# Two mixed slots among the last fold units, the other two near the end, in the expert stage of a gated attention block

## The chip, the cores and the metric

The kernel runs on one core of one Trainium2 chip. The metric is device time in microseconds (us) for one execution. TensorE is called PE here, its weight load PEld, VectorE DVE, ScalarE ACT, GpSimd POOL, and SyncE SP; an engine name with a q is that engine's own instruction queue.

## The reference, cut to what matters

```python
x = x + tanh(g_xattn) * attention(ctx, layernorm(x))       # 2048 rows of 256
xt = layernorm(x)                                          # 2048 x 256
idx = argmax(xt @ gate_w + gate_b, axis=-1)                # one of 8 experts for each row
all_out = einsum('td,edh->teh', xt, expert_w) + expert_b   # H = 512
sel = the row idx of all_out
x = x + tanh(g_ffn) * (sel @ out_w + out_b)                # back to 256 columns
```

Each of 2048 rows picks one of 8 experts. No nonlinearity stands between the expert's matrix and the output matrix, so the two can be multiplied into one 256 x 256 matrix for each expert.

## The kernel before

After the attention the kernel works on the expert part, and only the end of it, from about 178 us on, is touched by the change. Four things run there side by side.

**Fold units.** The product of an expert's matrix and the output matrix is made in 16 units, two for each expert (`NU` = 16, unit n belongs to expert n // 2). For unit n, PE runs 12 matmuls (`fold_products`, L1103), ACT copies the result as a 16 bit high part (`fold_hi_copy`, L563), and DVE makes the low part (`fold_lo_part`, L768).

**Sorting.** POOL has written the 2048 rows, sorted by expert, into `sorted_rows` in DRAM with 16 indirect DMAs. SP waits for all of them, then loads 19 slots of 128 rows back in turn (L344 reads the row number, L345 issues the load).

**Slots.** Four of the 19 slots are mixed: mixed slot s holds rows of the experts 2s and 2s + 1, and its product has 512 columns, 256 for each of the two. The other 15, called pure here, hold rows of one expert that is known only at run time; their products have 256 columns. `turns` is the order in which the slots are worked on; n counts places in this order, and all buffers go by n. For each n the steps are:

- `slot_norm(n)` normalises the slot's rows, on ACT for even n (L589) and on DVE for odd n (L942)
- `slot_transposes(n)` on PE (L1240, two transposes), into one of two PSUM banks
- `slot_hi(n)` on ACT (L596) and `slot_lo(n)` on DVE (L947) split the transposed rows into two 16 bit parts
- `slot_bias(n)` (L1253, one matmul) and `slot_products(n)` (L1262, six matmuls) on PE, into one of two other banks; the bias waits for the sum of slot n - 2
- `slot_sum(n)` on DVE adds the result to the rows: one instruction for a pure slot (L965), two for a mixed one (L959, L962)

**Evictions.** POOL sends each finished slot to the output with one indirect DMA (L493), in the order of `turns`. It waits for the sum of place n (`o_done`), then issues the DMA. The kernel ends when all 19 have landed.

All engines run their instructions in the order written out by hand in the blocks `scalar`, `vector` and `tensor`. Before, the first mixed slot is at place 0, the 14 next places are pure, and the three other mixed slots are at places 15 to 17. PE runs the folds 14 and 15 with the transposes of the places 0 and 1 between them, then place 0; from place 1 on it first waits until all 16 fold units have both parts.

Of the kernel before, what the change touches and what calls it, by code (L numbers as in the profile page):

```python
# [38 lines left out]
def bass_flamingo_gated_block(  # L39
# [12 lines left out]
    out: bass.AP,  # L52
):
    _, T, D = x.shape
    S = ctx_rows.shape[1]
    NE, H, _ = expert_wt.shape
# [9 lines left out]
    KD = D // P  # L66
# [3 lines left out]
    NU = NE * KD  # L70
# [5 lines left out]
    NP = NE // 2  # L76
    NR = NT - 1
    NSL = NP + NR
# [17 lines left out]
    with ExitStack() as stack:  # L96
# [132 lines left out]
        def sems(text):  # L229
            return [sem(name) for name in text.split()]  # L230
# [6 lines left out]
        ctx_loaded, small_loaded, ow_loaded, bias_loaded, bias_spread = sems(  # L237
            "ctx_loaded small_loaded ow_loaded bias_loaded bias_spread")
# [14 lines left out]
        wT_scaled, wT_hi_done, wT_lo_done, fold_ready, fold_hi_done, fold_lo_done = sems(  # L253
            "wT_scaled wT_hi_done wT_lo_done fold_ready fold_hi_done fold_lo_done")
# [22 lines left out]

        NG = NT // 2

        turns = [0] + list(range(NP, NSL - 1)) + list(range(1, NP)) + [NSL - 1]  # L280

        def weights(n, part):

            return wT[:, n, part, :, :] if below(n, WU) else wT_late[part][:, :, bass.ds((n - WU) * P, P)]
# [212 lines left out]
        def _(act):  # L497
# [16 lines left out]
            def group_high(n):  # L514
                src, (hi, _) = group_io(n)
                act.wait_ge(tr_ready, n + 1)
                nc.scalar.activation(hi, src, ACT.Copy).then_inc(tr_hi_done, 1)
# [42 lines left out]
            def fold_hi_copy(n):  # L560
                e, k = n // KD, n % KD
                act.wait_ge(fold_ready, n + 1)
                nc.scalar.activation(fold_hi[:, k, e * O:(e + 1) * O], ps[:, FOLD_BANKS[n % 4], 0:O], ACT.Copy,  # L563
                                     scale=gscale[:, 1:2]).then_inc(fold_hi_done, 1)

            def y2T_out(i, b):
                act.wait_ge(y2T_ready, i + 1)
                if not below(i, 2):
                    act.wait_ge(logits_ready, i - 1)
                nc.scalar.activation(y2T[:, b, 0, :, :], ps[:, T_BANKS[0], 0:D].rearrange("p (k t) -> p k t", k=KD),  # L570
                                     ACT.Copy).then_inc(y2T_hi_done, 1)
# [11 lines left out]
            def slot_norm(n):  # L583

                s = turns[n]
                act.wait_ge(slot_loaded[s], 16)
                if n >= 4:
                    act.wait_ge(zT_ready, n - 3)
                nc.scalar.activation(y2[:, n % 4, :], srt[:, s, 0:D], ACT.Identity, bias=srt[:, s, R_NMR:R_NMR + 1],  # L589
                                     scale=srt[:, s, R_RS:R_RS + 1]).then_inc(z_act, 1)  # L590

            def slot_hi(n):
                act.wait_ge(zT_ready, n + 1)
                if n >= 4:
                    act.wait_ge(o_ready, n - 3)
                nc.scalar.activation(y2T[:, n % 4, 0, :, :], ps[:, T_BANKS[n % 2], 0:D].rearrange("p (k t) -> p k t", k=KD),  # L596
                                     ACT.Copy).then_inc(zT_hi_done, 1)
# [22 lines left out]
            for n in range(3):  # L620
                fold_hi_copy(n)
            y2T_out(NT - 1, 1)
            for n in range(3, NU - 3):
                fold_hi_copy(n)
            slot_norm(0)
            fold_hi_copy(NU - 3)
            slot_hi(0)
            fold_hi_copy(NU - 2)
            slot_norm(2)
            slot_hi(1)  # L630
            fold_hi_copy(NU - 1)
            slot_norm(4)
            for n in range(2, NSL):
                slot_hi(n)
                if n % 2 and n + 3 < NSL:
                    slot_norm(n + 3)

        @block.vector
        def _(dve):
# [124 lines left out]
            def fold_lo_part(n):  # L764
                e, k = n // KD, n % KD
                dve.wait_ge(fold_hi_done, n + 1)
                w = slice(e * O, (e + 1) * O)
                nc.vector.scalar_tensor_tensor(out=fold_lo[:, k, w], in0=ps[:, FOLD_BANKS[n % 4], 0:O], scalar=gscale[:, 1:2],  # L768
                                               in1=fold_hi[:, k, w], op0=ALU.mult, op1=ALU.subtract).then_inc(fold_lo_done, 1)
# [166 lines left out]
            def slot_norm(n):  # L936

                s = turns[n]
                dve.wait_ge(slot_loaded[s], 16)
                if n >= 4:  # L940
                    dve.wait_ge(zT_ready, n - 3)
                nc.vector.tensor_scalar(y2[:, n % 4, :], srt[:, s, 0:D], srt[:, s, R_RS:R_RS + 1], srt[:, s, R_NMR:R_NMR + 1],  # L942
                                        ALU.mult, ALU.add).then_inc(z_dve, 1)

            def slot_lo(n):
                dve.wait_ge(zT_hi_done, n + 1)
                nc.vector.tensor_tensor(y2T[:, n % 4, 1, :, :], ps[:, T_BANKS[n % 2], 0:D].rearrange("p (k t) -> p k t", k=KD),  # L947
                                        y2T[:, n % 4, 0, :, :], ALU.subtract).then_inc(zT_lo_done, 1)
# [48 lines left out]
            fold_lo_part(3)  # L997
            fold_lo_part(4)
            route()
            for n in range(11, NU - 3):  # L1000
                fold_lo_part(n)
            slot_norm(1)
            fold_lo_part(NU - 3)
            slot_lo(0)
            fold_lo_part(NU - 2)
            slot_norm(3)
            slot_lo(1)
            fold_lo_part(NU - 1)
            for n in range(2, NSL):
                slot_lo(n)  # L1010
                slot_sum(n - 2)
                if n % 2 == 0 and n + 3 < NSL:
                    slot_norm(n + 3)
# [4 lines left out]
        def _(pe):  # L1018
# [77 lines left out]
            def fold_products(n):  # L1096
                pe.wait_ge(wT_lo_done, n + 1)
                if n >= 4:
                    pe.wait_ge(fold_lo_done, n - 3)
                m = 0  # L1100
                for c in range(KH):
                    for part, other in ((0, ow_hi), (0, ow_lo), (1, ow_hi)):
                        ins = nc.tensor.matmul(ps[:, FOLD_BANKS[n % 4], 0:O], weights(n, part)[:, c, :], other[:, c, :],  # L1103
                                               start=m == 0, stop=m == 3 * KH - 1)
                        m += 1
                ins.then_inc(fold_ready, 1)
# [55 lines left out]
            def counts():  # L1162
                pe.wait_ge(seen_ready, NT)
                nc.tensor.matmul(count_ps, ones16[:, :], seen[:, NT, :], start=True, stop=True).then_inc(counts_ready, 1)
# [64 lines left out]
            fold_products(5)  # L1229
            ranks(NT - 1)  # L1230
            counts()
            for n in range(6, NU - 2):
                fold_products(n)

            def slot_transposes(n):
                pe.wait_ge(z_dve if n % 2 else z_act, n // 2 + 1)
                if n >= 2:
                    pe.wait_ge(zT_lo_done, n - 1)
                for k in range(KD):
                    ins = nc.tensor.transpose(ps[:, T_BANKS[n % 2], k * P:(k + 1) * P], y2[:, n % 4, k * P:(k + 1) * P], ident[:, :])  # L1240
                ins.then_inc(zT_ready, 1)

            def slot_columns(n):
                if turns[n] < NP:
                    return slice(2 * turns[n] * O, 2 * (turns[n] + 1) * O)
                r = turns[n] - NP
                return bass.ds(((ids[r // GROUP] >> (ID_BITS * (r % GROUP))) & (NE - 1)) * O, O)

            def slot_bias(n):
                if n >= 2:  # L1250
                    pe.wait_ge(o_done, n - 1)
                w = 2 * O if turns[n] < NP else O
                nc.tensor.matmul(ps[:, O_BANKS[n % 2], 0:w], ones16[:, :], bias2[:, slot_columns(n)], start=True, stop=False)  # L1253

            def slot_products(n):
# [4 lines left out]
                for k in range(KD):  # L1260
# [4 lines left out]
                ins.then_inc(o_ready, 1)  # L1265

            slot_transposes(0)
            fold_products(NU - 2)
            slot_transposes(1)
            fold_products(NU - 1)  # L1270
            pe.wait_ge(slot_ids_ready, 1)
            ids = [nc.tensor.value_load(slot_ids[0:1, g:g + 1], min_val=0, max_val=(1 << ID_BITS * GROUP) - 1)
                   for g in range(WORDS)]
            pe.wait_ge(bias_spread, 48)
            pe.wait_ge(fold_hi_done, 2 * KD)
            pe.wait_ge(fold_lo_done, 2 * KD)
            for n in range(NSL):
                if n == 1:
                    pe.wait_ge(fold_hi_done, NU)
                    pe.wait_ge(fold_lo_done, NU)  # L1280
                slot_bias(n)
                if n + 2 < NSL:
                    slot_transposes(n + 2)
                slot_products(n)

# [33 lines left out]
```

## Time and profile before

| what | value |
|---|---|
| time, median of 3 runs | 219.65 us (219.64 to 219.75) |
| the profiled execution: its own time | 219.72 us |
| its span, from the first to the last instruction | 218.0 us |
| what lies around the span | 1.72 us |
| mean granted clock of PE | 0.995 |
| busy over the span: PE, DVE, POOL, ACT | 92%, 75%, 70%, 52% |
| the 19 evictions on POOL | 18.9 us busy, 993 ns each |
| the slot loads on SP | 19 of 129.5 KB, 2.1 us each from issue to landing (median) |

Times of instructions are microseconds from the start of the span. A matmul's row has its start and a modelled duration; matmuls overlap, so the time that one takes on the engine is read from the start of the next. The same holds for ACT and DVE, where the next start can lie up to 0.1 us before the end that the row shows. The end of an eviction's row on POOL isn't the landing of its data.

### The profile page before, as it was taken

The page shows a single profiled execution, that of the slowest core. Times are in us where ns is not written, and L with a number is a line of the kernel's source. Part 1 is how long each engine was busy: PE and PEld are TensorE (multiplying, and loading weights), DVE is VectorE, ACT ScalarE, POOL GpSimd, SP SyncE. Part 2 cuts the span into 40 slices and gives each one's busy share as a digit, 9 for nine tenths or more (in the row PEclk, how much of TensorE's full clock was granted, in tenths as well). Part 3 has the DMA queues.
Part 4 walks back from the last instruction along what each step waited for, and adds up shares of the span by engine and source line. Part 5 has one row for each costly group of instructions (what it writes and reads, how often), then busy time and mean ns, then how long its engine had stood idle before and what let it go on. Part 6 is the DMA issues. An engine that isn't in the chain of part 4 may idle for free.

```text
span 218.0 us, 5190 instructions
## 1 busy us (share of the span) xinstructions
PE 201.4 (92%) x1546; PEld 144.5 (66%) x1546; DVE 163.4 (75%) x523; ACT 113.0 (52%) x174; POOL 153.3 (70%) x200
## 2 busy tenths in 40 slices
PE   1999989999999999989999999999999999996980
PEld 1995434444443444778888979889999889685730
DVE  1699676989899998986887867677686895785860
ACT  2256595878778777855433334433344334653500
POOL 2357958989999866792969867888777820077773
PEclk9999999999999999999999999999999999999997
DMA  5999999991000050010024031331302313466321
GB/s 163 373 322 342 319 309 295 299 309 45 0 0 0 12 180 0 3 55 7 0 101 124 24 124 38 134 105 40 122 24 85 107 58 103 118 186 207 105 90 48
DMA packets 24700, 27.11 MB, mean 124 GB/s; under 512 B 2644, under 2 KB 23080, under 8 KB 24682
## 3 DMA queue, kind: packets, MB, share of 16 engines
q1 hardware_dynamic: 22730, 22.40, 34.7%
q0 software_dynamic: 1680, 4.22, 5.4%
q10 hardware_dynamic: 272, 0.26, 0.5%
q8 instruction: 10, 0.16, 0.3%
q14 instruction: 8, 0.07, 0.1%
HBM read 12.65 MB, written 13.76 MB: 121 GB/s over the span
## 4 chain that ended last, share of the span: by engine, by line
PE 57%; DVE 14%; POOL 8%; issue 6%; SPq 5%; DMA 4%; ACT 3%; POOLq 1%; DVEq 0%; ACTq 0%
PE ps L1044 21%; PE ps L1127 21%; PE ps L1068 4%; PE ps L1103 4%; SPq L344 3%; SPq L345 2%; DMA p_lo<-sorted_rows 2%; DVE smax L719 2%; PE ps L1262 2%; ACT prob L537 2%; DMA xr<-in_x_dram 2%; PE ps L1031 2%; POOL p_lo L397 2%; PE ps L1137 2%; POOL out_dram L493 1%
## 5 line engine op out<-in xcount | busy, mean ns | idle before, releaser
L1127 PE MATMUL ps<-cT_hi,p_hi 128*128 128x256 f16 x208 | 56.1, 272 | 0.8 <-DVE p_lo L761 0.8
L1127 PE MATMUL ps<-cT_hi,p_lo 128*128 128x256 f16 x194 | 52.8, 272 | 0.0
L1127 PE MATMUL ps<-cT_lo,p_hi 128*128 128x256 f16 x194 | 52.8, 272 | 0.0
L537 ACT ACTIVATE prob<-ps,nbias 128x2048 f32<-128x2048 f32 (+1 forms) x13 | 25.6, 1968 | 16.2 <-DVE nbias L722 12.7
L472 POOL TENSOR_SCALAR stage<-stage 128x512 f32<-128x512 f32 x16 | 23.9, 1495 | 13.9 <-ACT p_hi L557 7.9
L493 POOL DMA_INDIRECT out_dram<-p_lo x19 | 18.9, 993 | 19.9 <-DVE p_lo L962 14.7
L719 DVE TENSOR_REDUCE smax<-ps 128x2048 f32 (+2 forms) x12 | 27.5, 2291 | 5.2 <-PE ps L1044 5.1
L1044 PE MATMUL ps<-yT_hi,cT_hi 128*128 128x512 f16 (+1 forms) x104 | 28.7, 379 | 1.4 <-ACT prob L537 1.0
L1044 PE MATMUL ps<-yT_hi,cT_lo 128*128 128x512 f16 (+1 forms) x104 | 28.6, 379 | 0.0
L1044 PE MATMUL ps<-yT_lo,cT_hi 128*128 128x512 f16 (+1 forms) x104 | 28.6, 379 | 0.0
L540 ACT ACTIVATE p_hi<-prob 128x2048 f32 (+2 forms) x13 | 24.8, 1911 | 1.3
L1127 PEld LDWEIGHTS ps<-cT_hi,p_hi 128*128 128x128 f16 (+1 forms) x208 | 20.3, 98 | 3.7 <-DVE p_lo L761 1.1
L393 POOL CAST cT_hi<-ctxn 128x256 f16<-128x256 f32 (+1 forms) x12 | 16.0, 1332 | 9.1 <-DVE ctxn L731 9.1
L734 DVE TENSOR_TENSOR p_lo<-prob,p_hi 128x1536 f32 (+1 forms) x12 | 21.0, 1754 | 0.0
L1127 PEld LDWEIGHTS ps<-cT_hi,p_lo 128*128 128x128 f16 (+1 forms) x194 | 18.9, 98 | 2.3
L1127 PEld LDWEIGHTS ps<-cT_lo,p_hi 128*128 128x128 f16 (+1 forms) x194 | 18.9, 98 | 2.0
L1044 PEld LDWEIGHTS ps<-yT_hi,cT_hi 128*128 (+2 forms) x104 | 9.6, 99 | 15.2 <-issue 5.6
L575 ACT ACTIVATE bsd<-bstat,eps 128x1 f32<-128x1 f32 x16 | 4.7, 295 | 28.3 <-DVE bstat L839 28.3
L480 POOL DMA_INDIRECT sorted_rows<-xr,place x16 | 16.5, 1032 | 2.9 <-issue 2.9
L1044 PEld LDWEIGHTS ps<-yT_hi,cT_lo 128*128 (+2 forms) x104 | 10.3, 99 | 12.2
L1044 PEld LDWEIGHTS ps<-yT_lo,cT_hi 128*128 (+2 forms) x104 | 10.3, 99 | 11.7
L1262 PE MATMUL ps<-yT_hi,ctx 128*128 (+1 forms) x76 | 17.7, 295 | 0.0
(180 smaller groups left out, 458.1 us busy)
## 6 DMA issues: line engine op xcount, KB each, us to landing
sorted_rows<-empty SPq DMA_DIRECT2D x4, 2201.5 KB, 21.7
stage<-in_L_ffn_expert_w_t_dram SPq DMA_DIRECT2D x8, 512.0 KB, 4.1
p_lo<-sorted_rows SPq DMA_DIRECT2D x19, 129.5 KB, 2.1
xr<-in_x_dram SPq DMA_DIRECT2D x3, 512.0 KB, 6.4
ctx<-in_ctx_dram SPq DMA_DIRECT2D x1, 1536.0 KB
stage<-in_ctx_t_dram SPq DMA_DIRECT2D x1, 768.0 KB, 8.8
stage<-in_ctx_t_dram SPq DMA_DIRECT2D x1, 577.0 KB, 9.7
xr<-in_x_dram SPq DMA_DIRECT2D x2, 256.0 KB, 4.1
```

The lines of the kernel that those rows point to most:

```text
L393: nc.gpsimd.tensor_copy(hi, ctxn[0:r, :]).then_inc(ctxn_hi_done, 1)
L472: nc.gpsimd.tensor_scalar(unit, unit, W_SCALE, None, ALU.mult).then_inc(wT_scaled, 1)
L480: nc.gpsimd.indirect_dma_start(sorted_rows, bass.IndirectOffsetOnAxis(ap=place[:, i:i + 1], axis=0), xr[:, i, :], None).then_inc(sorted_ou ...
L493: nc.gpsimd.indirect_dma_start(out_rows, bass.IndirectOffsetOnAxis(ap=srt_id[:, s, R_ID:R_ID + 1], axis=0), srt[:, s, 0:D], None, bounds_c ...
L537: nc.scalar.activation(prob[0:r, b, :], ps[0:r, 4 * b:4 * b + 4, :].rearrange("p a c -> p (a c)"), ACT.Exp, bias=nbias[0:r, bass.ds(j, 1)] ...
L540: nc.scalar.activation(p_hi[0:r, bass.ds(j, 1), :].rearrange("p a t -> p (a t)"), prob[0:r, b, :], ACT.Copy).then_inc(p_hi_ready, 1)
L719: nc.vector.tensor_reduce(smax[0:r, c], ps[0:r, 4 * b:4 * b + 4, :].rearrange("p a c -> p (a c)"), AX_X, ALU.max).then_inc(smax_done, 1)
L734: nc.vector.tensor_tensor(p_lo[0:r, c, 0:POOL_T].rearrange("p a t -> p (a t)"), prob[0:r, b, 0:POOL_T], p_hi[0:r, c, 0:POOL_T].rearrange(" ...
L1044: ins = nc.tensor.matmul(ps[0:r, 4 * b + c, :], w, other[:, k, c * BANK:(c + 1) * BANK], start=first, stop=last)
L1068: nc.tensor.transpose(ps[:, 5, c * P:(c + 1) * P], ident[:, :], ident[:, :])
L1127: ins = nc.tensor.matmul(ps[:, C_BANKS[b], 0:D], left[0:right.shape[0], j, bass.ds(i * P, P)], right, start=j == 0 and m == 0, stop=j == N ...
L1262: ins = nc.tensor.matmul(ps[:, O_BANKS[n % 2], 0:w], y2T[:, n % 4, part, k, :], other[:, k, columns], start=False, stop=m == 3 * KD - 1)
```

## The change

The order of the slots becomes: mixed slot 0, mixed slot 1, the 14 pure slots 4 to 17, mixed slots 2 and 3, and pure slot 18. So places 0 and 1 are mixed, 2 to 15 pure, 16 and 17 mixed, 18 pure. The products of the places 0 and 1 need only the first eight fold units; they go between the folds 13, 14 and 15 on PE, and the wait for all 16 units stands ahead of the products of place 2. The normalisations go one fold unit up, the splits and the sums of the places 0 to 2 follow.

```diff
-        turns = [0] + list(range(NP, NSL - 1)) + list(range(1, NP)) + [NSL - 1]
+        turns = [0, 1] + list(range(NP, NSL - 1)) + list(range(2, NP)) + [NSL - 1]
...
@@ ScalarE
-            for n in range(3, NU - 3):
+            for n in range(3, NU - 4):
                 fold_hi_copy(n)
             slot_norm(0)
+            fold_hi_copy(NU - 4)
+            slot_hi(0)
+            slot_norm(2)
             fold_hi_copy(NU - 3)
-            slot_hi(0)
+            slot_hi(1)
             fold_hi_copy(NU - 2)
-            slot_norm(2)
-            slot_hi(1)
+            slot_hi(2)
+            slot_norm(4)
             fold_hi_copy(NU - 1)
-            slot_norm(4)
-            for n in range(2, NSL):
+            for n in range(3, NSL):
                 slot_hi(n)
                 if n % 2 and n + 3 < NSL:
                     slot_norm(n + 3)
@@ VectorE
-            for n in range(11, NU - 3):
+            for n in range(11, NU - 4):
                 fold_lo_part(n)
             slot_norm(1)
+            fold_lo_part(NU - 4)
+            slot_lo(0)
+            slot_norm(3)
             fold_lo_part(NU - 3)
-            slot_lo(0)
+            slot_lo(1)
+            slot_sum(0)
             fold_lo_part(NU - 2)
-            slot_norm(3)
-            slot_lo(1)
+            slot_lo(2)
+            slot_sum(1)
             fold_lo_part(NU - 1)
-            for n in range(2, NSL):
+            slot_lo(3)
+            slot_norm(5)
+            for n in range(4, NSL):
                 slot_lo(n)
                 slot_sum(n - 2)
                 if n % 2 == 0 and n + 3 < NSL:
@@ TensorE
-            for n in range(6, NU - 2):
+            for n in range(6, NU - 3):
                 fold_products(n)
...
             slot_transposes(0)
+            fold_products(NU - 3)
+            slot_transposes(1)
+            pe.wait_ge(bias_spread, 48)
+            pe.wait_ge(fold_hi_done, 4 * KD)
+            pe.wait_ge(fold_lo_done, 4 * KD)
+            slot_bias(0)
+            slot_products(0)
             fold_products(NU - 2)
-            slot_transposes(1)
+            slot_transposes(2)
+            slot_bias(1)
+            slot_products(1)
             fold_products(NU - 1)
             pe.wait_ge(slot_ids_ready, 1)
             ids = [nc.tensor.value_load(slot_ids[0:1, g:g + 1], min_val=0, max_val=(1 << ID_BITS * GROUP) - 1)
                    for g in range(WORDS)]
-            pe.wait_ge(bias_spread, 48)
-            pe.wait_ge(fold_hi_done, 2 * KD)
-            pe.wait_ge(fold_lo_done, 2 * KD)
-            for n in range(NSL):
-                if n == 1:
+            for n in range(2, NSL):
+                slot_bias(n)
+                if n == 2:
+                    slot_transposes(3)
+                    slot_transposes(4)
                     pe.wait_ge(fold_hi_done, NU)
                     pe.wait_ge(fold_lo_done, NU)
-                slot_bias(n)
-                if n + 2 < NSL:
+                elif n + 2 < NSL:
                     slot_transposes(n + 2)
                 slot_products(n)
```

## Rows read from the trace of the kernel before

**Rows 1.** Timeline of POOL: start, duration, instruction; in brackets idle time before and releaser.

```profile
190.47 1.00 POOL L493 DMA_INDIRECT out_dram<-p_lo  x1 [14.38 <-DVE p_lo L962]
191.78 0.99 POOL L493 DMA_INDIRECT out_dram<-p_lo  x1 [0.30 <-DVE p_lo L965]
193.07 0.98 POOL L493 DMA_INDIRECT out_dram<-p_lo  x1 [0.30 <-DVE p_lo L965]
...
200.81 0.98 POOL L493 DMA_INDIRECT out_dram<-p_lo  x1 [0.30 <-issue]
...
213.83 0.98 POOL L493 DMA_INDIRECT out_dram<-p_lo  x1 [0.30 <-issue]
```

**Rows 2.** Timeline of DVE, from the last folds to the last mixed sum.

```profile
184.38 0.48 DVE L768 SCALAR_TENSOR_TENSOR yT_lo<-ps,gscale,yT_hi 128x256 f16<-128x256 f32 x1 [0.51 <-ACT yT_hi L563]
184.78 0.41 DVE L947 TENSOR_TENSOR ctx<-ps,ctx 128x256 f16<-128x256 f32 x1
...
187.43 0.48 DVE L768 SCALAR_TENSOR_TENSOR yT_lo<-ps,gscale,yT_hi 128x256 f16<-128x256 f32 x1 [0.34 <-ACT yT_hi L563]
...
188.66 0.48 DVE L959 SCALAR_TENSOR_TENSOR p_lo<-ps,share,p_lo 128x256 f32<-128x256 f32 x1
189.18 0.48 DVE L962 SCALAR_TENSOR_TENSOR p_lo<-ps,share,p_lo 128x256 f32<-128x256 f32 x1
...
191.34 0.42 DVE L965 SCALAR_TENSOR_TENSOR p_lo<-ps,p_lo 128x256 f32<-128x256 f32 x1
...
199.53 0.42 DVE L965 SCALAR_TENSOR_TENSOR p_lo<-ps,p_lo 128x256 f32<-128x256 f32 x1
...
211.21 0.48 DVE L962 SCALAR_TENSOR_TENSOR p_lo<-ps,share,p_lo 128x256 f32<-128x256 f32 x1
```

**Rows 3.** The chain that ended last: loads on SP's queue, and one load until its landing.

```profile
179.73 0.37 SPq L345
...
183.07 0.33 SPq L345
...
193.36 4.90 DMA p_lo<-sorted_rows
```

**Rows 4.** DMA issues of the page: KB each, median us from issue to landing.

```profile
p_lo<-sorted_rows SPq DMA_DIRECT2D x19, 129.5 KB, 2.1
```

**Rows 5.** Timeline of PE, from fold 13 to the products of place 2.

```profile
182.36 0.27 PE L1103 MATMUL ps<-ow_hi,p_hi 128*128 128x256 f16 x1
...
183.67 0.38 PE L1240 MATMUL ps<-ident,ctx 128*128 128x128 f32 x2
183.89 0.27 PE L1103 MATMUL ps<-ow_hi,p_hi 128*128 128x256 f16 x1
...
186.62 0.27 PE L1103 MATMUL ps<-ow_hi,p_lo 128*128 128x256 f16 x1
186.73 0.38 PE L1253 MATMUL ps<-p_hi,ones 128*128 128x512 f16 x1
186.94 0.38 PE L1240 MATMUL ps<-ident,ctx 128*128 128x128 f32 x2
187.16 0.38 PE L1262 MATMUL ps<-yT_hi,ctx 128*128 128x512 f16 x1
...
188.46 0.27 PE L1253 MATMUL ps<-p_hi,ones 128*128 x1
188.56 0.38 PE L1240 MATMUL ps<-ident,ctx 128*128 128x128 f32 x2
188.78 0.27 PE L1262 MATMUL ps<-yT_hi,ctx 128*128 x1
...
190.00 0.28 PE L1253 MATMUL ps<-p_hi,ones 128*128 x1 [0.40 <-DVE p_lo L962]
...
190.92 0.27 PE L1262 MATMUL ps<-yT_hi,ctx 128*128 x1
```

**Rows 6.** Timeline of ACT: the normalisation of place 0.

```profile
182.93 0.59 ACT L589 ACTIVATE ctx<-p_lo 128x256 f32<-128x256 f32 x1
```

## The prediction

> **What bounds the kernel now.** I read the page first: PE is the busiest engine over the whole span, but the change touches only the last 36 us, so I went on to the timelines of that stretch, engine by engine. POOL's is the one that decides. The 19 evictions start at 190.47, 191.78, 193.07 and so on to 213.83 [rows 1]: 18 steps in 23.36 us, 1.298 us each, and the idle time before each is 0.30 us, which is only the gap that this kind of instruction leaves. So from the first eviction to the last POOL is never short of a finished slot, and the end of the kernel is the start of the first eviction plus 18 steps plus a fixed rest: 4.15 us to the end of the span at 218.0, and 1.72 us around it, 219.72 in all.
>
> The first eviction follows the sum of place 0, which ends at 189.18 + 0.48 = 189.66 [rows 2], by 0.81 us. Two later places are almost as tight. One load needed 4.90 us to land, at 198.26 [rows 3], where the median is 2.1 [rows 4]; behind it the sum of place 8 ends at 199.95 [rows 2], and with 0.81 us the eviction could start at 200.76. It started at 200.81 [rows 1]. The mixed sum of place 17 ends at 211.69 [rows 2], plus 0.81 is 212.50; that eviction starts one step before the last, at 212.54. So three points bind within 0.1 us of each other: the first sum, the late load, and the end of PE's work. Starting the first eviction sooner gains only as far as the others allow. And every place between must keep up, which is where I expect this change to lose.
>
> **PE's order, step by step.** No instruction is added; only a pure and a mixed slot change places in the order, so PE's total stays. What matters is when place 2, now the first pure one, is ready. The sizes from [rows 5]: a fold 1.31 us (182.36 to 183.67), a pair of transposes 0.22 (183.67 to 183.89), a mixed bias 0.21 (186.73 to 186.94), six mixed products 1.30 (187.16 to 188.46), a pure bias 0.10 (188.46 to 188.56), and pure products 0.11 apart, like those of a fold.
>
> After the change the transposes of place 0 stand ahead of fold 13, which began at 182.36. Their rows come with the first load: issued at 179.73, landed 2.1 us later [rows 3, 4], so 181.83. ACT's normalisation takes 0.59 [rows 6], to 182.42. PE's wake-up after a wait lies between nothing and 0.34 us, the time from the first sum's end at 189.66 to the bias behind it at 190.00 [rows 2, 5]; that bias has to work out a run-time address first and a transpose does not, so I take 0.15. The transposes start at 182.57, and all folds behind them lose 0.21 us.
>
> From there: transposes to 182.79, fold 13 to 184.10, transposes of place 1 to 184.32, bias and products of place 0 (1.51) to 185.83, fold 14 to 187.14, transposes of place 2 to 187.36, place 1 (1.51) to 188.87, fold 15 to 190.18. Then the bias of place 2 and two pairs of transposes, to 190.72. Here the moved wait stands. Before, fold 15's last matmul issued at 186.62, so PE was free at 186.73, and its low part was done at 187.43 + 0.48 = 187.91 [rows 2, 5]: 1.18 us. Place 0 lay over that time, 1.73 us of static work, so the wait cost nothing. After the change place 0 and place 1 are used up, and only 0.54 us of work covers the 1.18. The low part is done at 191.36; the products have run-time addresses, so I take the 0.34 us wake-up, and they start at 191.70. The sixth starts 0.55 later, at 192.25; its row lasts 0.27 and, as between the products and the first sum (188.66), some 0.04 us pass: the sum of place 2 starts at 192.56 and ends 0.42 later, at 192.98.
>
> Before, place 2's sum ended at 191.34 + 0.42 = 191.76 [rows 2]. So it is 1.22 us later: a second mixed slot in place of a pure one ahead of it, 0.21 us for the transposes that wait, and about 1 us of bare wait at the last fold, against the 0.56 us by which place 2's bias had waited for the first sum.
>
> **What the others do.** ACT and DVE have the same instructions in another order. DVE's normalisation of place 3 now stands ahead of the low part of fold 13 and waits for the fourth load, issued at 183.07, landed about 185.17 [rows 3, 4]. That low part and the split of place 1 queue behind it: three steps of at most 0.48 [rows 2], to 186.6. PE wants the split only at 187.36, so this costs nothing, with 0.7 us to spare. The sum of place 0 follows, two steps and 1.00 us, to 187.6, and the first eviction starts at 188.4, about 2 us earlier than now. The sum of place 1 ends at about 190.07 and its eviction starts at 190.88, 0.9 us earlier. SP's queue is past none of this: the loads go out at the same rate and sizes, in the new order. No DMA is moved past another.
>
> **The sum.** The third eviction needs the sum at 192.98 and POOL's 0.81: 193.79, where it started at 193.07 before (it had 0.50 us of slack against its own sum). From here 16 steps follow as before, if every later sum is in time. Pure slots take PE about 1.0 us, less than a step of 1.298. The late load gives place 8's sum at 199.95, and it is now wanted only at 193.79 + 6 x 1.298 - 0.81 = 200.77. Behind it PE has one mixed slot less, 0.65 us. So POOL stays busy to the end, and the end moves by 193.79 - 193.07 = 0.72 us. The first two evictions are gained, and the gain is handed back as idle time of POOL ahead of the second and third.
>
> The profiled execution would take 219.72 + 0.72 = 220.44; it lay 0.07 above the median of the runs, so I say 220.4, 0.3% slower.
>
> **Bounds of the unknown.** POOL's 0.81 was seen after a long idle time; after a short one it could be as little as the gap of 0.30 [rows 1]. With that, and no wake-up on PE at either wait (0.15 and 0.34 less), the third eviction is at 192.79 and the end 0.28 us earlier than now: 219.4. I take the 0.81, because this case too is a POOL that has run dry. Above, the first wake-up may be 0.34, and the run-time address, which PE's own queue used to work out under place 0, may show with another wake-up of 0.34: 0.53 more, 220.9.
>
> The Trainium skill bears on the largest of these. "DMA: Bandwidth & Descriptors", section "Anatomy of one DMA — SWDGE (gpsimd) path", puts the dispatch by the sequencer at about 50 ns. By that the third eviction would start at 193.03 and the time would be unchanged, 219.6. The trace speaks against it with the 0.81 us, but for one idle start only.
>
> **Rivals.**
> - *POOL restarts quickly* (no change). If an eviction follows its sum by 0.30 us when POOL was idle only briefly, the third starts at 193.28 and the end moves by 0.21: 219.9. For it: every busy start shows 0.30. Against it: the only idle start shows 0.81. Chance 0.20. The rule of the skill above belongs to this case.
> - *The early start carries through* (faster). Then evictions run unbroken from 188.4, and nothing but the two other bounds holds them: with the late load, 0.05 us is gained; if that load lands at the median this time, the shorter end of PE gives 0.65, so 219.0. It decides once place 2's sum ends more than 0.44 us ahead of 192.26, the latest end that keeps the old start; that is 191.82. PE's listed work alone, from 182.36 without any wait, would let the sum end at 191.79. So both waits must vanish, and one of them is ACT's and DVE's 1.18 us. Chance 0.08.
> - *An early load is late* (much slower). DVE stands at place 3's normalisation. If the fourth load takes 4.9 instead of 2.1 us, the split of place 1 ends near 189.4 instead of 186.6, place 1 loses 2 us on PE, and the time is 222.4. For it: one load of 19 did this. Against it: it came with evictions running, and here none are. Chance 0.05.
> - The forecast, 0.3% slower: chance 0.67.
>
> **Numbers.** A difference of 0.2%, 0.44 us, is about what a measurement of this kernel can tell from no change. Of the forecast's 0.67 I give 0.05 to ends below that. Faster 0.08; within 0.2% 0.20 + 0.05 = 0.25; slower 0.62 + 0.05 = 0.67. The range reaches down to the lower bound and a little beyond, 219.3, and up past the upper one, 221.1; the late load and most of the faster case lie outside.
>
> **What would show it.** Right: evictions 0 and 1 some 2 and 1 us earlier, POOL idle ahead of the second and third for well over 0.30 us, then 16 unbroken steps; PE idle for about 1 us between the transposes of place 4 and the first pure products; place 2's sum near 193.0. Wrong: a third eviction before 193.1, an eviction that follows its sum by much less than 0.8 us after a short idle time, or gaps on POOL later than the third. If PE shows no wait at the last fold, the step that fails is the 1.18 us; if place 0 is much later than 185.8, it is the first load or the wake-up.

## The result, and the profile after

The changed kernel takes 220.25 us (220.17 to 220.63, ten runs), the kernel before, measured beside it, 219.74. The ratio is 1.0024, with a 95% interval of 1.0014 to 1.0033: slower by about 0.5 us. The forecast was 220.4, slower by 0.7 us or 0.3%.

The profiled execution has a span of 218.6 us, 0.6 more than before. POOL's timeline shows where they are; it answers to [rows 1].

```profile
187.98 1.00 POOL L493 DMA_INDIRECT out_dram<-p_lo  x1 [11.85 <-DVE p_lo L964]
190.91 0.99 POOL L493 DMA_INDIRECT out_dram<-p_lo  x1 [1.93 <-DVE p_lo L964]
193.67 0.98 POOL L493 DMA_INDIRECT out_dram<-p_lo  x1 [1.77 <-DVE p_lo L967]
194.95 0.98 POOL L493 DMA_INDIRECT out_dram<-p_lo  x1 [0.30 <-issue]
...
201.40 1.11 POOL L493 DMA_INDIRECT out_dram<-p_lo  x1 [0.31 <-DVE p_lo L967]
...
214.43 0.98 POOL L493 DMA_INDIRECT out_dram<-p_lo  x1 [0.30 <-issue]
```

The first eviction starts 2.49 us earlier, the second 0.87 us earlier, the third 0.60 us later. Ahead of the second and the third POOL stands idle for 1.93 and 1.77 us, and the row names who ended it: a sum on DVE (L964 and L967 are the lines 962 and 965 of before). From the third on the gap is 0.30 us again, and 16 steps of (214.43 - 193.67) / 16 = 1.298 us in the mean follow. So the last eviction is late by what the third one was, 0.60 us. The mean hides one thing: the steps take 1.28 to 1.30 us, but one, behind the row of 1.11 us, takes 1.42. The kernel before has one such step too, of 1.41 us:

```profile
202.10 1.11 POOL L493 DMA_INDIRECT out_dram<-p_lo  x1 [0.31 <-DVE p_lo L965]
```

So the two ends compare; the profiles of several runs below have no such step, and end about 0.1 us sooner for it.

PE's timeline from fold 13 to the first pure products answers to [rows 5]; PE's lines are now eight higher.

```profile
182.54 0.44 PE L1248 MATMUL ps<-ident,ctx 128*128 128x128 f32 x2
182.82 0.27 PE L1111 MATMUL ps<-ow_hi,p_hi 128*128 128x256 f16 x1
...
185.85 0.27 PE L1111 MATMUL ps<-ow_hi,p_hi 128*128 128x256 f16 x1
...
188.89 0.27 PE L1111 MATMUL ps<-ow_hi,p_hi 128*128 128x256 f16 x1
...
190.20 0.27 PE L1261 MATMUL ps<-p_hi,ones 128*128 x1
190.31 0.60 PE L1248 MATMUL ps<-ident,ctx 128*128 128x128 f32 x4
191.59 0.27 PE L1270 MATMUL ps<-yT_hi,ctx 128*128 x1 [0.68 <-ACT yT_hi L563]
...
192.14 0.27 PE L1270 MATMUL ps<-yT_hi,ctx 128*128 x1
```

Place 0 ends at 185.85 and place 1 at 188.89, where the folds 14 and 15 begin. Behind the transposes of the places 3 and 4 PE has nothing to do for 0.68 us, until the parts of fold 15 are there. The view names ACT's high part as the releaser; the wait asks for both parts, and DVE's low part, below, ends last.

DVE's timeline answers to [rows 2].

```profile
186.17 0.47 DVE L961 SCALAR_TENSOR_TENSOR p_lo<-ps,share,p_lo 128x256 f32<-128x256 f32 x1
186.68 0.48 DVE L964 SCALAR_TENSOR_TENSOR p_lo<-ps,share,p_lo 128x256 f32<-128x256 f32 x1
...
189.61 0.48 DVE L964 SCALAR_TENSOR_TENSOR p_lo<-ps,share,p_lo 128x256 f32<-128x256 f32 x1
190.91 0.48 DVE L770 SCALAR_TENSOR_TENSOR yT_lo<-ps,gscale,yT_hi 128x256 f16<-128x256 f32 x1 [0.81 <-ACT yT_hi L563]
191.31 0.41 DVE L949 TENSOR_TENSOR ctx<-ps,ctx 128x256 f16<-128x256 f32 x1
191.64 0.41 DVE L944 TENSOR_SCALAR ctx<-p_lo 128x256 f32<-128x256 f32 x1
191.96 0.42 DVE L949 TENSOR_TENSOR ctx<-ps,ctx 128x256 f16<-128x256 f32 x1
192.45 0.42 DVE L967 SCALAR_TENSOR_TENSOR p_lo<-ps,p_lo 128x256 f32<-128x256 f32 x1
```

Three sums end at 187.16, 190.09 and 192.87; the evictions start 0.82, 0.82 and 0.80 us later. The last low part ends at 191.39, and the first product starts 0.20 us behind it. Between it and the sum of place 2 DVE does three other things: the split of place 3, the normalisation of place 5, the split of place 4. They end at 192.38, only just ahead of the sum. That mattered in the experiments.

### The profile page after: what moved, and what is told of

It reads as the page before. It is cut to its first block, busy times and chain, and to the rows that moved or that the text cites. A ratio compares the mean times of both kernels' runs of the same rounds, so it can differ in the third digit from the quotient of the medians.

```text
span 218.6 us, 5190 instructions
## 1 busy us (share of the span) xinstructions
PE 201.0 (92%) x1546; PEld 143.2 (66%) x1546; DVE 163.5 (75%) x523; ACT 113.1 (52%) x174; POOL 153.2 (70%) x200
## 4 chain that ended last, share of the span: by engine, by line
PE 64%; DVE 14%; POOL 8%; ACT 4%; issue 4%; DMA 2%; POOLq 1%; DVEq 0%; SPq 0%; ACTq 0%
PE ps L1052 21%; PE ps L1135 20%; PE ps L1111 10%; PE ps L1270 6%; PE ps L1248 2%; DVE smax L721 2%; DMA xr<-in_x_dram 2%; ACT prob L537 2%; POOL p_lo L397 2%; PE ps L1145 2%; POOL out_dram L493 1%; PE ps L1039 1%; PE ps L1261 1%; DVE stat L655 1%; POOL cT_hi L393 1%
```

## The experiments

The theory: the end is the third eviction plus 16 steps, and the third eviction is late because the first pure slot finds the last fold's parts uncovered, with two mixed slots used up ahead of it. Rivals: the second mixed slot at the start costs all of it, wherever it stands; any slot put among the folds costs it; and, left from the prediction, an early first eviction can carry through if something else gives way. Each kernel was timed beside the kernel before, whose medians in the three sessions were 219.80, 219.72 and 219.82 us.

**The wait taken away.** Both parts of unit 15 come from the bank of unit 13, as soon as that is there, so the kernel leaves out the true weights of that unit:

```diff
+                source = n if n < NU - 1 else NU - 3
-                act.wait_ge(fold_ready, n + 1)
+                act.wait_ge(fold_ready, source + 1)
+                if n == NU - 1:
+                    act.wait_ge(fold_lo_done, NU - 2)
... ACT and DVE then read ps[:, FOLD_BANKS[source % 4], 0:O]
```

> The changed kernel, but both parts of fold unit 15 are made from the bank of unit 13 (so the last expert's second half is that of another unit); the matmuls of unit 15 still run, and the wait for all 16 units is met before PE comes to it. If the bare wait of 0.68 us at the last fold is what makes place 2 late, its products start near 190.8 in place of 191.59. If nothing else holds the sum, the third eviction moves from 193.67 to about 193.0 and the time from 220.25 to about 219.6. If a second chain lies close behind (ACT's normalisation of place 6 and split of place 4, then DVE's split of place 4, all ahead of the sum of place 2), only about 0.25 us are gained: 220.0. If the second mixed slot ahead of place 2 is the whole cost and the wait lies beside it, the time stays at 220.25.

It took 220.11 us, ratio 1.0010 (0.9994 to 1.0025). PE's and DVE's timelines of this run:

```profile
190.44 0.60 PE L1251 MATMUL ps<-ident,ctx 128*128 128x128 f32 x4
190.87 0.27 PE L1273 MATMUL ps<-yT_hi,ctx 128*128 x1
```

```profile
191.27 0.42 DVE L952 TENSOR_TENSOR ctx<-ps,ctx 128x256 f16<-128x256 f32 x1 [0.66 <-ACT ctx L599]
191.61 0.52 DVE L947 TENSOR_SCALAR ctx<-p_lo 128x256 f32<-128x256 f32 x1
192.06 0.40 DVE L952 TENSOR_TENSOR ctx<-ps,ctx 128x256 f16<-128x256 f32 x1
192.38 0.41 DVE L970 SCALAR_TENSOR_TENSOR p_lo<-ps,p_lo 128x256 f32<-128x256 f32 x1
```

The wait is gone, the products start at 190.87 in place of 191.59. But the sum of place 2 starts at 192.38, hardly sooner than the 192.45 of the changed kernel, because DVE does three steps ahead of it: the split of place 3, which waits 0.66 us for ACT, the normalisation of place 5, and the split of place 4. So the second of the three cases is the one that the rows show, with about 0.14 us gained in place of 0.25: two chains lie side by side, and taking one away shows the other. By the times alone, whose interval reaches no difference from the kernel before, the case wouldn't be decided.

**The sum put ahead of that split**, on top of the edit above:

```diff
             slot_norm(5)
+            slot_sum(2)
             for n in range(4, NSL):
                 slot_lo(n)
-                slot_sum(n - 2)
+                if n > 4:
+                    slot_sum(n - 2)
```

> As the run before, and DVE does the sum of place 2 ahead of the split of place 4. If the bare wait is the main cost and the split the second chain, the third eviction starts near 192.9 and the time is 219.5, that is 0.7 us under the changed kernel and a little under the kernel before. If the split ahead of the sum costs nothing, this run equals the one before. If the wait isn't the cost, 220.25.

219.94 us, ratio 1.0011 (1.0000 to 1.0023), so 0.3 us under the changed kernel where 0.7 were expected. The sum starts at 191.87:

```profile
189.95 0.47 DVE L773 SCALAR_TENSOR_TENSOR yT_lo<-ps,gscale,yT_hi 128x256 f16<-128x256 f32 x1
191.09 0.42 DVE L952 TENSOR_TENSOR ctx<-ps,ctx 128x256 f16<-128x256 f32 x1 [0.66 <-ACT ctx L599]
191.43 0.52 DVE L947 TENSOR_SCALAR ctx<-p_lo 128x256 f32<-128x256 f32 x1
191.87 0.40 DVE L970 SCALAR_TENSOR_TENSOR p_lo<-ps,p_lo 128x256 f32<-128x256 f32 x1
```

DVE idles for 0.66 us ahead of the split of place 3, whose transposes come only behind fold 15 on PE, and the normalisation of place 5 follows. I had missed that this pair is a third chain. The third eviction starts at 193.07, just where the kernel before has it [rows 1]; the fourth loses 0.09 us more, with 0.39 us of idle time ahead of it.

**The order alone**, in the kernel before: one line, `turns` as in the changed kernel.

> The kernel before with the new order of the slots alone (mixed slots at places 0 and 1, two at places 16 and 17); no slot is moved among the folds. My reading is that the first eviction stays at 190.47 and that the second mixed slot makes the second one late: products of place 1 end near 190.2, two sums to 191.4, eviction near 192.2 in place of 191.78, and 17 steps follow: 220.15. If the order alone costs nothing, because POOL has slack there, 219.7. If the shorter work of PE at the end is worth something, 219.1.

220.19 us, ratio 1.0014 (0.9999 to 1.0029). POOL's first three evictions:

```profile
190.49 1.00 POOL L493 DMA_INDIRECT out_dram<-p_lo  x1 [14.37 <-DVE p_lo L962]
192.21 1.04 POOL L493 DMA_INDIRECT out_dram<-p_lo  x1 [0.72 <-DVE p_lo L965]
193.56 0.98 POOL L493 DMA_INDIRECT out_dram<-p_lo  x1 [0.30 <-DVE p_lo L965]
```

As read: no slot was moved among the folds, and the second mixed slot makes the second eviction late by 0.4 us. A shorter end of PE brought nothing. The interval just reaches no difference, so the cost rests on POOL's rows: its last eviction starts at 214.19, where it is 213.83 in [rows 1].

**One mixed slot early**, with the old order: place 0 between the folds 13 and 14, place 1 pure.

```diff
-        turns = [0, 1] + list(range(NP, NSL - 1)) + list(range(2, NP)) + [NSL - 1]
+        turns = [0] + list(range(NP, NSL - 1)) + list(range(1, NP)) + [NSL - 1]
... ACT and DVE follow; PE, behind place 0:
             fold_products(NU - 2)
-            slot_transposes(2)
-            slot_bias(1)
-            slot_products(1)
             fold_products(NU - 1)
...
-            for n in range(2, NSL):
+            for n in range(1, NSL):
                 slot_bias(n)
-                if n == 2:
+                if n == 1:
+                    slot_transposes(2)
                     slot_transposes(3)
-                    slot_transposes(4)
                     pe.wait_ge(fold_hi_done, NU)
                     pe.wait_ge(fold_lo_done, NU)
```

> The old order of the slots, and only place 0 goes between the folds 13 and 14; place 1 is pure and waits for all 16 units. My reading: the first eviction near 188.0, 2.5 us earlier than in the kernel before, but PE waits barely for about 0.8 us at the last fold, the sum of place 1 ends near 191.1, the second eviction starts near 191.9 in place of 191.78, and 17 steps follow: 219.9. If the early first eviction carries through, 217.3 to 219.1. If the loss of the changed kernel comes from any slot among the folds and not from the second one, 220.25.

220.13 us, ratio 1.0016 (1.0007 to 1.0025). PE waits 0.68 us, the sum of place 1 ends at 191.23, and POOL:

```profile
188.02 1.00 POOL L493 DMA_INDIRECT out_dram<-p_lo  x1 [11.86 <-DVE p_lo L963]
192.04 0.99 POOL L493 DMA_INDIRECT out_dram<-p_lo  x1 [3.02 <-DVE p_lo L966]
```

The second eviction is at 192.04, 0.14 later than worked out, and the time 0.2 us over it. The early first eviction is lost whole at the second, with PE's wait and a single mixed slot at the start.

**The wait covered by the second mixed slot**: in the changed kernel place 1 goes behind fold 15.

```diff
             fold_products(NU - 2)
             slot_transposes(2)
-            slot_bias(1)
-            slot_products(1)
             fold_products(NU - 1)
...
+            slot_bias(1)
+            slot_products(1)
... DVE: the low part of unit 15 ahead of the sum of place 1
```

> The changed kernel with place 1, the second mixed slot, behind fold 15 in place of ahead of it, so that its 1.5 us lie over the last fold's parts. PE's bare wait should go (0.68 us to about nothing). If that wait alone were the price, the time would fall to 219.6. My reading is that the sum of place 1 now ends near 191.4, the second eviction starts near 192.2 in place of 190.91, the third one step later at 193.5 in place of 193.67, and the time is 220.1: a covered wait that gains nearly nothing, since the next bound stands right behind it.

220.07 us, ratio 1.0016 (1.0007 to 1.0025). PE's wait is gone, but the second eviction is late, and the third follows it:

```profile
192.12 0.99 POOL L493 DMA_INDIRECT out_dram<-p_lo  x1 [3.17 <-DVE p_lo L964]
193.42 0.98 POOL L493 DMA_INDIRECT out_dram<-p_lo  x1 [0.32 <-issue]
```

The last three runs each lose 0.3 to 0.4 us: the second mixed slot without a bare wait (the order alone), the bare wait without a second mixed slot (one slot early), and two mixed slots with the wait covered. So each of the two costs about as much without the other, and neither by itself is the cause. In all three the loss comes by way of the second eviction, where the changed kernel loses at the third.

**High parts first.** Four of the six products of place 2 need only the high part of the folded weights. They go first, and the wait for the low part stands ahead of the last two; DVE sums place 2 ahead of the split of place 4.

```diff
... DVE as where the sum was put ahead; PE:
+                terms = [(k, part, other) for k in range(KD) for part, other in ((0, fold_hi), (0, fold_lo), (1, fold_hi))]
+                if n == 2:
+                    terms = sorted(terms, key=lambda term: term[2] is fold_lo)
+                for m, (k, part, other) in enumerate(terms):
+                    if n == 2 and m == 2 * KD:
+                        pe.wait_ge(fold_lo_done, NU)
...
                     pe.wait_ge(fold_hi_done, NU)
-                    pe.wait_ge(fold_lo_done, NU)
```

> The changed kernel; place 2 does its four products with the high part of the folded weights first and waits for the low part only ahead of the last two, and DVE sums place 2 ahead of the split of place 4. The sixth product should start near 191.7 in place of 192.14. If the wait and the queue on DVE together set the third eviction, it starts near 193.2 in place of 193.67, and the time is 219.8, about that of the kernel before. If only DVE's and ACT's queue counted, 220.1.

219.80 us, ratio 0.9995 (0.9980 to 1.0010): the loss of the change is undone. The third eviction starts at 193.03 in place of 193.67:

```profile
193.03 0.98 POOL L493 DMA_INDIRECT out_dram<-p_lo  x1 [1.28 <-DVE p_lo L967]
```

The wait is no single wait any more (the rows call the two parts of the folded weights yT_hi and yT_lo):

```profile
190.16 0.60 PE L1250 MATMUL ps<-ident,ctx 128*128 128x128 f32 x4
190.86 0.60 PE L1275 MATMUL ps<-yT_hi,ctx 128*128 x4
191.38 0.38 PE L1275 MATMUL ps<-yT_lo,ctx 128*128 x2
```

This run has both edits. DVE's new order alone was not run; in the changed kernel PE's last product starts at 192.14 and its row lasts 0.27, so the sum at 192.45 had no room to start sooner.

**A version from these parts.** From the kernel before: place 0, the only mixed slot at the start, between the folds 14 and 15; high parts first at place 1; one of the mixed slots from the end at place 9; ACT and DVE in the order that follows.

```diff
+        turns = [0] + list(range(NP, NP + 8)) + [1] + list(range(NP + 8, NSL - 1)) + [2, 3, NSL - 1]
... PE
             slot_transposes(1)
+            pe.wait_ge(bias_spread, 48)
+            pe.wait_ge(fold_hi_done, 2 * KD)
+            pe.wait_ge(fold_lo_done, 2 * KD)
+            slot_bias(0)
+            slot_products(0)
             fold_products(NU - 1)
... and place 1 as place 2 of the run before
```

> Built from the kernel before: place 0, still the only mixed slot at the start, goes between the folds 14 and 15; place 1 does its products with the high part first; one of the three mixed slots near the end goes to place 9. By my reading all three bounds of the kernel before are eased: the first eviction starts near 189.0, the second near 191.3 in place of 191.78, and all later ones follow in steps of 1.298, with PE 0.65 us shorter at the end: 219.3, 0.2% under the kernel before. If a load lands as late as in the profile of before (198.26), it binds instead and the time is 219.7. If the gain of an early first eviction is lost at place 1 as in the run with one slot early, 220.1.

219.12 us (219.07 to 219.15), ratio 0.9970 (0.9959 to 0.9981): faster than both kernels.

```profile
189.02 1.00 POOL L493 DMA_INDIRECT out_dram<-p_lo  x1 [12.85 <-DVE p_lo L962]
191.30 0.99 POOL L493 DMA_INDIRECT out_dram<-p_lo  x1 [1.28 <-DVE p_lo L965]
192.61 0.98 POOL L493 DMA_INDIRECT out_dram<-p_lo  x1 [0.32 <-issue]
...
213.25 0.98 POOL L493 DMA_INDIRECT out_dram<-p_lo  x1 [0.30 <-issue]
```

The second eviction sets the end: 191.30, 0.48 us ahead of [rows 1]. The last is 0.58 us ahead, since this profile has no step of 1.41 us.

**Which part of it.** Three runs answer. The same kernel with the old order (three mixed slots at the places 15 to 17):

> As the combined kernel, with the old order: three mixed slots at the places 15 to 17. If the end of PE's work is a bound only 0.05 us behind the first eviction, as I read from the kernel before, nothing is left of the gain: 219.7. If it isn't, this run equals the combined kernel, 219.3.

219.22 us, ratio 0.9977 (0.9968 to 0.9987). I had reckoned with no gain; the order makes nearly no difference. The same again, but place 1 waits for both parts ahead of all its products:

> The combined kernel with the old order, but place 1 waits for both parts of the last fold ahead of all its products, as the kernel before does. PE should show a bare wait of about 0.6 us again, the sum of place 1 end near 190.9 in place of 190.57, and the second eviction start near 191.7, where the kernel before has it: 219.65, no gain, though the first eviction is 1.4 us earlier. If the early place 0 were the source of the combined kernel's gain, 219.2.

219.83 us, ratio 1.0006 (0.9997 to 1.0016). The first eviction starts at 189.15, but PE waits 0.68 us and the second eviction starts at 191.96:

```profile
189.83 0.27 PE L1265 MATMUL ps<-yT_hi,ctx 128*128 x1 [0.68 <-ACT yT_hi L563]
191.96 0.99 POOL L493 DMA_INDIRECT out_dram<-p_lo  x1 [1.81 <-DVE p_lo L965]
```

And the high parts first in the kernel before, without any move:

> The kernel before with nothing but the high parts first at place 1. There place 0 covers the last fold's parts and PE has no wait, so nothing should change: 219.7. If the order of the products were worth something by itself, 219.3 or less.

219.68 us, ratio 0.9995 (0.9986 to 1.0004). So neither the move, with the order on ACT and DVE that goes with it, nor the order of the products shows a gain alone; the two together gain 0.5 to 0.6 us.

## Why the prediction was right

- **The mechanism.** POOL's unbroken row of evictions bounds the end, the change starts it sooner, and POOL then runs dry ahead of the second and third. All shown, with 190.88 worked out for the second and 190.91 found, 193.79 and 193.67 for the third. The first came at 187.98, not 188.4, because DVE's three steps ahead of its sum were taken at their rows' full durations and overlap.
- **PE's order.** The transposes of place 0 at 182.57 (182.54 found), place 0 done at 185.83 (185.85), place 1 at 188.87 (188.89), fold 15 at 190.18 (190.20). That it fits to 0.03 us is in part luck: ahead of the first transposes the normalisation ended 0.07 us later than worked out, and PE's wake-up behind it was 0.05 us in place of 0.15. The low part came 1.19 us behind it (1.18 worked out).
- **The term that was mis-sized** is PE's wake-up at the moved wait: 0.34 us taken, 0.20 found. With it the bare wait between issues is 0.84 us, from 190.75 to 191.59, in place of 0.98, and the forecast of +0.72 becomes +0.58; the profiles show +0.60, the medians +0.51. The view's 0.68 counts from the end of a matmul's row.
- **POOL's 0.81 us.** The rival that a POOL idle only briefly restarts in 0.30 us is refuted: 0.82 and 0.80 us after 1.93 and 1.77 us of idle time. The reading behind that rival was wrong too: the 0.30 us lie between two rows on POOL and not between a sum and its eviction. In [rows 1] too every eviction starts at least 0.81 us after its own sum. The Trainium skill's 50 ns for the dispatch ("DMA: Bandwidth & Descriptors", section "Anatomy of one DMA — SWDGE (gpsimd) path") is not what stands between a sum and the row of its eviction here.
- **A reading that was wrong, though it did no harm.** I counted three bounds of the kernel before. The late load and the end of PE's work are not two. PE idled for 1.80 us behind the late load before; in the run with the old order and no such load, its last mixed sum ended at 210.62, not at 211.69, with the same three mixed slots at the end. The run with the high parts first alone, also without a late load, has it at 210.80. The rows of the kernel before and of the run with the old order:

```profile
200.28 0.28 PE L1253 MATMUL ps<-p_hi,ones 128*128 x1 [1.80 <-DVE p_lo L965]
```

```profile
210.14 0.48 DVE L962 SCALAR_TENSOR_TENSOR p_lo<-ps,share,p_lo 128x256 f32<-128x256 f32 x1
```

- **A chain that I had not named.** The step took place 2's sum as ready when PE was. DVE's splits of the places 3 and 4 ended 0.07 us ahead of it. They cost nothing in the changed kernel, but they kept the first experiment from gaining more than 0.14 us.
- **Equal steps.** The sum took 16 steps over from the kernel before as 1.298 us each, one of 1.41 us among them. The changed kernel's profile happens to have one of that kind as well; without it the end would have lain 0.1 us lower.

The rivals of an early start that carries through and of a late early load did not occur: the first four loads landed after 2.0 to 2.1 us, and the second eviction lost what the first had gained. What makes a load late stays open. In the profile of before an instruction packet lay on the DMA engines in the same stretch, and one did in other runs without a late load; no experiment was made on it.

## What to carry to other kernels

Where one engine works through a row of equal steps and ends the kernel, list for each item when it is ready and when the row wants it; starting the row sooner gains only what the next items allow, and here it was handed back at the second or third. Work that covers a latency has a price that shows when it is moved away: before moving it, ask what else could lie there, such as the part of the next step that needs only half of the result. And when a wait is taken away without much gain, look at the queues of the other engines for chains that end almost together.

## What was not expected of the hardware

An eviction's row on POOL starts 0.80 to 0.82 us after the sum that releases it, whether POOL was idle for 14.4, 11.9, 3.0, 1.9 or 1.3 us before, while one that was not kept waiting follows its predecessor by 0.30 us. That isn't a price of running dry. In the profiles of both kernels and of the ten experiments no eviction starts sooner than 0.79 us after its sum, also where POOL was hardly idle: in the combined version the sum of place 2 ends at 191.81, and its eviction starts at 192.61, 0.80 us later, after 0.32 us of idle time.

```profile
191.40 0.41 DVE L965 SCALAR_TENSOR_TENSOR p_lo<-ps,p_lo 128x256 f32<-128x256 f32 x1
```

So in these runs an eviction starts 0.80 us after its sum or 0.30 us after its predecessor's row, whichever is later, give or take 0.03 us.
